# A recurrent network step in three parts: one float32 and two split into bfloat16, with p made by GpSimd and ScalarE

## The diff under test

The chunks form three parts, of 3, 3 and 2. The first is float32, the other two are three-part bfloat16, and each has its own PSUM tile, transpose, sum, addition and tanh. p is kept multiplied by BETA (and so are the forces), so that m is a plain difference: GpSimd makes m, p and their sums, ScalarE makes the products with constants (`way`), and VectorE no longer makes m, p, m_all and p_open. TensorE's loop is over pairs of stages instead of steps. The core of the diff:

```diff
+FIRST = [0, 3, 6, 8]
+SIZE = [FIRST[g + 1] - FIRST[g] for g in range(3)]
...
-    BEFORE = 7
+    BEFORE = 4
...
-            def to_high(s, k, w):
+            def to_group(g, i, k, w):
...
+                cols = SIZE[g] * LANES
...
                 for j in range(J):
+                    mm = eng.matmul(lanes[g][j * LANES:j * LANES + PARTS * B, 0:cols], held,
+                                    parts[w][:, k, at + j * cols:at + (j + 1) * cols],
...
+            with eng.Fori(0, 2 * T) as pair:
+                count = eng.snap(pair + 1)
+                for i in range(2):
+                    eng.wait_ge(act_ready[LOW][i], count)
+                    for k in range(FIRST[MID]):
+                        to_low(i, k)
+                    eng.wait_ge(lanes_turned[MID][i], count)
+                    eng.wait_ge(parts_ready[LOW][i], count)
+                    for k, w in LOW_TO_HIGH:
+                        to_group(MID, i, k, w)
+                    eng.wait_ge(lanes_turned[HIGH][i], count)
                     for k, w in LOW_TO_HIGH[:BEFORE]:
+                        to_group(HIGH, i, k, w)
+                    eng.wait_ge(act_ready[MID][i], count)
+                    for k in range(FIRST[MID], FIRST[HIGH]):
+                        to_low(i, k)
+                    eng.wait_ge(act_ready[HIGH][i], count)
+                    for k in range(FIRST[HIGH], CH):
+                        mm = to_low(i, k)
+                    mm.then_inc(lanes_ready[LOW][i], 1)
+                    eng.wait_ge(parts_ready[MID][i], count)
+                    for k in range(FIRST[MID], FIRST[HIGH]):
+                        for w in range(PARTS):
+                            to_group(MID, i, k, w)
+                    eng.wait_ge(parts_ready[HIGH][i], count)
+                    for k in range(FIRST[HIGH], CH):
+                        for w in range(PARTS):
+                            mm = to_group(MID, i, k, w)
+                    mm.then_inc(lanes_ready[MID][i], 1)
                     for k, w in LOW_TO_HIGH[BEFORE:]:
+                        to_group(HIGH, i, k, w)
+                    for k in range(FIRST[MID], CH):
                         for w in range(PARTS):
+                            mm = to_group(HIGH, i, k, w)
+                    mm.then_inc(lanes_ready[HIGH][i], 1)
...
# ScalarE, third stage
+                make_act(LOW, 2)
+                eng.wait_ge(m3_ready, step)
+                make_way(way3, m3, 2.0 * BETA * K, way3_ready)
+                make_act(MID, 2)
+                make_act(HIGH, 2)
+                make_square(3)
...
# GpSimd, third stage
+                    add(m_twice, m_mid, m_mid, m_twice_ready)
+                    eng.wait_ge(way3_ready, step)
+                    add(p4, p0, way3, p4_ready)
+                    eng.wait_ge(m_twice_ready, step)
+                    add(m_most, m_twice, m0, m_most_ready)
                     eng.wait_ge(p4_ready, step)
+                    subtract(last_force, forced, p4, last_force_ready)
+                    wait_q(2, step)
+                    subtract(m4, Q[3], p4, m4_ready)
...
# VectorE, third stage
+                take_lanes(LOW, 2, second)
                 eng.wait_ge(gain_one_ready, step)
                 eng.wait_ge(gain_two_ready, step)
                 make_end(gain_both, gain_two, 2.0, gain_one, gain_both_ready)
+                add_lanes(LOW, 2, step, second)
+                take_lanes(MID, 2, second)
+                make_rest(LOW, 1, second)
+                sum_parts(MID, 2, second)
+                make_last(LOW, 1, second)
+                add_lanes(MID, 2, step, second)
+                take_lanes(HIGH, 2, second)
                 eng.wait_ge(last_force_ready, step)
                 eng.wait_ge(gain_both_ready, step)
+                make_end(gain_forced, last_force, 0.5 * DT / BETA, gain_both, gain_forced_ready)
+                sum_parts(HIGH, 2, second)
+                make_rest(MID, 1, second)
+                add_lanes(HIGH, 2, step, second)
+                make_last(MID, 1, second)
```

More of the change, by code:

```diff
@@ L40, in build @@
     ROUNDS = T // ROUND
-    G = 2
-    PER = CH // G
     J = P // LANES
-    HALF = 512
-    LOW_TO_HIGH = [(k, w) for k in range(PER) for w in range(PARTS)]
-    BEFORE = 7
-    assert T % ROUND == 0 and N == 2 * HALF and PARTS * B <= LANES and HALF == PER * P
+    WHOLE = SIZE[LOW] * P
+    REST = N - WHOLE
+    LOW_TO_HIGH = [(k, w) for k in range(SIZE[LOW]) for w in range(PARTS)]
+    BEFORE = 4
+    assert T % ROUND == 0 and CH == FIRST[-1] and PARTS * B <= LANES
     ctx = ExitStack()
@@ L66, in build @@
         bias_wide = state("bias_wide")
[L69 to L72, removed]
+        whole = sbuf("whole", [P, CH, WHOLE])
+        parts = [sbuf(f"parts{w}", [P, CH, REST], BF16) for w in range(PARTS)]
+        rows = sbuf("rows", [P, CH, REST])
+        left = sbuf("left", [P, CH, REST])
         act_words = [sbuf(f"act_words{i}", [P, CH, PARTS, B]) for i in range(2)]
@@ L81, in build @@
         p0, p2, p3, p4, p_open = state("p0"), state("p2"), state("p3"), state("p4"), state("p_open")
+        betas = state("betas")
         m0, m2, m3, m4 = state("m0"), state("m2"), state("m3"), state("m4")
-        m_mid, m_most, m_all = state("m_mid"), state("m_most"), state("m_all")
-        forced, force = state("forced"), state("force")
+        way0, way2, way3, way_all = state("way0"), state("way2"), state("way3"), state("way_all")
+        m_mid, m_twice, m_most, m_all = state("m_mid"), state("m_twice"), state("m_most"), state("m_all")
+        scaled, forced, force, last_force = state("scaled"), state("forced"), state("force"), state("last_force")
         ends = [state(f"ends{s}") for s in range(STAGES)]
@@ L109, in build, with by_turn @@
         out_made = sem("out_made")
+        def by_turn(name):
+            return [[sem(f"{name}_{group}{i}") for i in range(2)] for group in ("low", "mid", "high")]
         def by_stage(name):
             return [sem(f"{name}{s}") for s in range(STAGES)]
[L115 to L119, removed]
@@ L150, in _ @@
             eng.dma_start(Q[0][:, :, :], cond).then_inc(cond_loaded, 16)
+            eng.dma_start(bias_col[:, :], bias).then_inc(bias_loaded, 16)
             for k in range(CH):
[L152 to L157, removed]
+                eng.dma_start(rows[:, k, :], coupling[:, k, WHOLE:N]).then_inc(rows_loaded[k], 16)
+            load(0, 0)
+            for k in range(CH):
+                eng.dma_start(whole[:, k, :], coupling[:, k, 0:WHOLE]).then_inc(coupling_loaded, 16)
+            load(1, 1)
             with eng.Fori(0, ROUNDS - 1) as r:
@@ L191, in _ @@
             eng.wait_ge(parts_made, PARTS * CH)
[L192 to L202, removed]
-                    for k, w in LOW_TO_HIGH[:BEFORE]:
[L204 to L208, removed]
+            eng.wait_ge(lanes_turned[LOW][0], 1)
@@ L219, in _ @@
             eng.wait_ge(cond_loaded, 16)
-            for g in range(G):
+            for g in range(3):
                 eng.activation(of_group(act_words[0], g)[:, :, 0, :], of_group(Q[0], g), ACT.Tanh)\
@@ L234, in _, with make_act, make_square @@
                 clips = eng.snap(step + 1)
-                for s in range(STAGES):
-                    after = (s + 1) % STAGES
+                def make_act(g, s):
                     made = U if s == 3 else Q[s + 1]
[L238 to L246, removed]
+                    eng.wait_ge(q_ready[g][s], step)
+                    eng.activation(of_group(act_words[(s + 1) % 2], g)[:, :, 0, :], of_group(made, g), ACT.Tanh)\
+                       .then_inc(act_ready[g][(s + 1) % 2], 1)
+                def make_square(s):
+                    eng.activation(square[s][:, :, :], Q[s][:, :, :], ACT.Square).then_inc(square_ready[s], 1)
+                make_act(LOW, 0)
+                eng.wait_ge(m0_ready, step)
+                make_way(way0, m0, BETA * K, way0_ready)
+                make_act(MID, 0)
+                make_act(HIGH, 0)
+                make_square(1)
+                make_act(LOW, 1)
+                eng.wait_ge(m2_ready, step)
+                make_way(way2, m2, BETA * K, way2_ready)
+                make_act(MID, 1)
+                make_act(HIGH, 1)
+                make_square(2)
+                make_act(LOW, 2)
[4 more added lines that the diff above has]
+                make_square(3)
+                eng.wait_ge(m_all_ready, step)
+                make_way(way_all, m_all, BETA * EPSILON * DT / 6.0, way_all_ready)
+                make_act(LOW, 3)
+                make_act(MID, 3)
+                make_act(HIGH, 3)
+                eng.wait_ge(q_clipped, clips)
+                make_square(0)
         @block.gpsimd
@@ L251, in count, with add, subtract, make_forced @@
                 return value if isinstance(value, int) else eng.snap(value)
[L253 to L265, removed]
+            def add(made, a, b, ready):
```

(171 more changed lines are left out.)

155 lines of the change are left out of this document (58 added, 97 removed).

## The program it belongs to

```python
def _derivative(q, p, drive, coupling, bias):
    i_couple = jnp.tanh(q) @ coupling.T            # (8 x 1024) @ (1024 x 1024)
    dq = q - q ** 3 / 3.0 - p + drive + i_couple + bias
    dp = EPSILON * (q + ALPHA - BETA * p)
    return (dq, dp)
# k1..k4 at q, q + DT/2 k1, q + DT/2 k2, q + DT k3; weights 1, 2, 2, 1; q and p clipped to +-20
q_trace = scan over T=512 of _rk4_step, started with q0 = p0 = cond_2048
return x + q_trace
```

## Baseline

| | |
|---|---|
| median of three runs | 6738.38 us (6736.85 to 6738.66) |
| profiled execution, its own time | 6737.03 us |
| its span in the trace | 6735.2 us |
| granted TensorE clock | full, 9 in every slice |
| PE busy, weight loads busy | 6688.0 us, 6340.8 us |
| VectorE busy | 5540.6 us, 33302 instructions |
| ScalarE busy | 1307.0 us, 6164 instructions |
| GpSimd busy | 1237.3 us, 3588 instructions |

### Profiler output for the unedited kernel

How to read it: one execution, slowest core, us unless ns; L and a number is a source line. 1 busy time by engine, 2 the same in 40 slices (tenths; PEclk the granted TensorE clock), 3 DMA queues, 4 the chain that set the end, 5 groups by cost and what they waited for, 6 DMA issues and landing times.

```text
span 6735.2 us, 720527 instructions
## 1 busy us (share of the span) xinstructions
PE 6688.0 (99%) x327680; PEld 6340.8 (94%) x327680; DVE 5540.6 (82%) x33302; ACT 1307.0 (19%) x6164; POOL 1237.3 (18%) x3588
## 2 busy tenths in 40 slices
PE   8999999999999999999999999999999999999999
PEld 7999999999999999999999999999999999999999
DVE  7888888888888888888888888888888888888888
ACT  2111111111111111111111111111111111111111
POOL 1111111111111111111111111111111111111111
PEclk9999999999999999999999999999999999999999
DMA  0000000000000000000000000000000000000000
GB/s 30 5 5 6 5 5 5 6 5 5 5 5 6 5 5 5 6 5 5 5 5 6 5 5 5 5 6 5 5 5 6 5 5 5 5 6 5 5 5 5
DMA packets 39463, 37.90 MB, mean 6 GB/s; under 512 B 4640, under 2 KB 37408, under 8 KB 39456
## 3 DMA queue, kind: packets, MB, share of 16 engines
q1 hardware_dynamic: 39456, 37.80, 1.8%
HBM read 21.01 MB, written 16.78 MB: 6 GB/s over the span
## 4 chain that ended last, share of the span: by engine, by line
PE 99%; issue 0%; DVE 0%; SPq 0%; DMA 0%; POOL 0%; POOLq 0%
PE lanes L175 59%; PE lanes L184 41%; DMA bias_col<-in_L_cond_bias 0%; DVE parts L328 0%; DVE left L325 0%; SPq L152 0%; SPq L153 0%; SPq L150 0%; POOL last_force L291 0%; POOLq L52 0%; DVE p L389 0%; DVE p L320 0%; DVE turned L362 0%; DVE bias_wide L317 0%
## 5 line engine op out<-in xcount | busy, mean ns | idle before, releaser
L175 PE MATMUL lanes<-whole,act_words 128*8 128x128 f32 x131072 | 4338.2, 273 | 40.6 <-DVE parts L328 27.2
L175 PEld LDWEIGHTS lanes<-whole,act_words 128*8 128x8 f32 x131072 | 3190.2, 89 | 386.4 <-ACT act_words L241 341.5
L184 PE MATMUL lanes<-parts,act_words 128*24 128x128 bf16 x196608 | 3495.9, 219 | 2.4 <-issue 2.4
L184 PEld LDWEIGHTS lanes<-parts,act_words 128*24 128x24 bf16 x196608 | 3197.8, 93 | 3.6 <-issue 2.8
L362 DVE STREAM_TRANSPOSE turned<-lanes 128x128 f32<-128x128 f32 x4096 | 1280.8, 313 | 482.1 <-PE lanes L175 398.8
L241 ACT ACTIVATE act_words<-Q 128x32 f32<-128x32 f32 x3072 | 704.9, 229 | 4004.6 <-DVE Q L381 4004.6
L334 DVE TENSOR_TENSOR act_words<-act_words 128x32 f32<-128x32 f32 x4097 | 873.7, 213 | 533.6 <-ACT act_words L241 520.9
L340 DVE TENSOR_TENSOR act_words<-act_words 128x32 f32<-128x32 f32 x4097 | 738.3, 180 | 0.0
L368 DVE TENSOR_REDUCE current<-turned 128x32 f32<-128x96 f32 x2048 | 543.0, 265 | 0.0
L385 DVE SCALAR_TENSOR_TENSOR m<-p,Q 128x64 f32<-128x64 f32 x2048 | 455.2, 222 | 106.6
L241 ACT ACTIVATE act_words<-U 128x32 f32<-128x32 f32 x1024 | 234.8, 229 | 1404.8 <-DVE U L381 1404.8
(11 more groups left out here) (32 smaller groups left out, 2101.8 us busy)
## 6 DMA issues: line engine op xcount, KB each, us to landing
x_in<-in_x SPq DMA_DIRECT2D x128, 128.0 KB, 2.1
out<-x_out SPq DMA_DIRECT2D x128, 128.0 KB, 1.7
whole<-in_L_cond_coupling SPq DMA_DIRECT2D x8, 256.0 KB, 5.8
rows<-in_L_cond_coupling SPq DMA_DIRECT2D x8, 256.0 KB, 5.9
Q<-in_cond SPq DMA_DIRECT2D x1, 32.0 KB, 1.7
bias_col<-in_L_cond_bias SPq DMA_DIRECT2D x1, 4.0 KB, 6.2
```

Source lines behind the costliest of these rows:

```text
L175: mm = eng.matmul(lanes[0][j * LANES:j * LANES + B, :], act_words[s % 2][:, k, 0, :], whole[:, k, j, :, :].rearrange("p c i -> p (c i)"), ...
L184: mm = eng.matmul(lanes[1][j * LANES:j * LANES + PARTS * B, :], held, parts[w][:, k, j, :, :].rearrange("p c i -> p (c i)"), start=(k, w) ...
```

## Measured

Slower: a run takes 6.6% more time than it did.

The kernel takes 7180.72 us (median of 4 runs, 7179.29 to 7181.59) where it took 6737.66 us: ratio 1.0658, 95% interval 1.0644 to 1.0671. It is slower by 443 us, 0.216 us in each of the 2048 stages. The profiled execution took 7181.59 us, its span 7179.8 us, at full TensorE clock.

What follows compares the result with a forecast made beforehand. The prediction took TensorE's stream as the bound, VectorE second: 3.10 us a stage plus 0.1 for the last_force wait made 3.20, about 6530 us with the start, 8 in 10 between 6150 and 6850; faster 0.68.

Steps and rivals of the forecast that it cites:

- the sum: Whole kernel: 3.10 us a stage plus 0.1 us gives 3.20 us, so about 6530 us with the start.
- The stream: TensorE, each stage: fewer column steps give 3.01 us from 3.12; some 0.1 us may come back for 64-column instructions; 3.10 taken.
- The first tanh: TensorE's weight-load wait, 0.167 us a stage: mostly goes, as about 1.1 us of groups lie behind the early part.
- TensorE's loop ends: TensorE, ends of its loop: the prediction has no term for them.
- VectorE and GpSimd: VectorE as second bound: nearly all fixed cost, 3.0 to 3.25 us a stage; waiting for last_force behind GpSimd additions adds 0.1.
- The stall on last_force: VectorE, third stage: waits behind a ScalarE scaling and GpSimd additions, perhaps 0.4 us a step, 0.1 us a stage.
- The slower outcome: 64-column groups cost as much as 96-column ones and VectorE's extra operations miss their windows: 6860 us; slower given 0.28.

## Review

### Why the prediction was wrong

The kernel became 443 us slower, 6.6%, because the change shortened nothing in TensorE's stream, so that new stalls found nothing to be paid from, and because it brought two kinds of stalls: the ends of TensorE's loop, and waits for VectorE. The forecast was 6530 us, added up from 3.20 us a stage (2048 of them are 6554 us, so the sum itself is some 25 us off); measured are 7180.72 us, 3.506 us a stage.

**The stream: 3.10 us forecast, 3.11 us measured.** This step held, and for its reason. It said that 3.6% fewer column steps (7168 to 6912) save 0.1 us a stage, and that 0.1 us comes back if 64-column matmuls take more than half the time of 128-column ones. A stage without waits takes 3.09 or 3.10 us before and 3.11 us after. In the traces bfloat16 matmuls, each with its weight load, start 13.6 ns apart at 128 columns (kernel before), 10.4 ns at 96 and 8.1 ns at 64. Half of 13.6 is 6.8, so the 96 matmuls of the third part cost 0.13 us a stage more than by columns. Below 64 columns nothing is gained: with 32 columns streamed instead of 64, or with 8 columns of weights instead of 24, the distance stayed 8.1 ns in the long run of them and the kernel moved by 8 us and by less than 1 us. That the time stays with the number of pairs is shown; which piece of the engine sets it isn't. The Trainium skill, "TensorE: Matmul & The Clock Gate", section "Wait — 56ns, not 53.3ns?", gives a floor of about 25 ns between matmul starts; for matmuls in four different column groups these traces show a lower one, 8.1 ns, or 32 ns from one to the next in the same group.

**The first tanh: "the 0.167 us mostly goes".** It went where the sum looked: in two of four stages the first float32 loads follow without a gap. But in the other two stands a loop end.

**The step that failed: TensorE's loop ends, counted as nothing.** The change makes the loop a pair of stages, 1024 ends instead of 512, and puts them behind 64-column matmuls. At each the weight loads now stop for 0.34 or 0.35 us, 0.69 us a step, 353 us over the kernel. At one end of two the tanh of the next stage had long been there, so that all 0.35 us are the loop's. At the other the tanh was late as well: 0.24 us of waiting for it came to light when the loop end was moved away, so the ends alone are about 0.45 us a step, 230 us.

A loop's end isn't that dear everywhere: in the kernel before, where the matmuls ahead of it have 128 columns, 512 more of them cost 18 us, beside a wait for the tanh of 0.15 us that was there anyhow. With the loop turned, so that it begins in the middle of a stage and float32 matmuls stand ahead of its end, one end of two fell from 0.35 to 0.05 us and the kernel took 7044.12 us, 137 us less. That is less than the 230 us: the other end still shows 0.24 us.

The traces show what differs. From the start of the loop's branch, which takes 0.21 us, to the first load of the next pass it is 0.35 us in every one of these kernels. The engine meanwhile takes the loads that were issued ahead of the branch: none after the change (0.35 us show), five in the kernel before (0.20 us), and with the loop turned 12 at one end (0.05 us) and 4 at the other (0.24 us). My reading is that the sequencer gets ahead of the engine only where matmuls are long, and hardly at all where a pair is done in 8.1 ns; at the end that stayed dear, the third part's tanh came only some 0.3 us of work earlier, so that little could be issued ahead. No run tests that. The Trainium skill, "Advanced Engine Details and Errata", section "Engine Queue Depths", gives TensorE a queue of 64. These traces don't show it full at a loop end: when the branch began, at most about 28 instructions (12 loads and 16 matmuls) had still to start.

**VectorE and GpSimd: 0.1 us a stage forecast, 0.21 us measured.** The stall on last_force was seen and nearly sized right: 0.4 us a step forecast, 0.40 us more in that stage, and 166 us (0.32 us a step) came back when VectorE took gain_forced, which waits for last_force, after the third part's addition instead of before its sum. An in-order engine had held up the third part's tanh for a value that was needed only later. What the sum left out are the waits in the first and second stage, 0.45 us a step together, for splittings of the tanh into its bfloat16 parts that VectorE made too late; this is read from the trace. VectorE has 75 operations a step instead of 65 and is busy 6195.1 us instead of 5540.6, though it lost the work on p: narrower operations cost hardly less. And the work given to GpSimd isn't free for VectorE: a splitting of 128x24 takes 0.31 us beside a GpSimd addition and 0.17 us without one.

With both changes taken together, gain_forced later on VectorE and the loop turned on TensorE, the kernel takes 6871.48 us: the two causes are 309 of the 443 us by experiment. For the remaining 134 us its trace shows one loop end at 0.24 us a step, a splitting late by 0.17 us beside a GpSimd addition, and a fourth stage of 3.48 us, where a run of 140 loads takes 0.20 us longer than where nothing waits and VectorE is busy for 3.09 us. That part is read from the trace and wasn't taken out by a run.

The terms as measured, 3.11 + 0.17 (loop ends, 0.06 of it the late tanh beneath one of them) + 0.21, give 3.49 us of the 3.506. So of the 0.31 us a stage that the forecast was short, 0.17 lie at the loop ends (0.11 by the ends alone) and 0.11 in the waits that VectorE's term left out. The slower outcome that the prediction named, 3.35 us a stage, had 64-column groups at the price of 96-column ones, which isn't so (8.1 against 10.4 ns a matmul), and VectorE late, which is; the loop ends stand in neither sum.

### What to carry to other kernels

Before work is cut into narrower pieces, count instructions as well as columns, on TensorE and on VectorE: here 3.6% fewer column steps were worth nothing, since a 64-column matmul with its weight load took 8.1 ns and not half of the 13.6 ns of 128 columns. Put a loop's end on TensorE behind its longest instructions and away from waits, and look at the weight loads' idle time there, since a loop end that cost 0.035 us in one kernel showed as 0.35 us in the next. On an engine that works in order, place the instruction that waits for a slow partner after everything that others are waiting for.

### What the runs showed of the hardware

- Matmuls in four column groups side by side, each with its own weight load, started 13.6 ns apart at 128 columns, 10.4 ns at 96 and 8.1 ns at 64. At 32 columns, or with 8 columns of weights instead of 24, it was 8.1 ns still.
- A loop end on TensorE took 0.35 us from its branch to the next load in all these kernels, and showed as 0.35, 0.24, 0.20 and 0.05 us by how many loads were left to start when the branch began (0, 4, 5 and 12). Of the 0.20 us in the kernel before, 0.15 us lay beside a wait for the tanh.
- A 128x24 splitting on VectorE took 0.31 us beside a GpSimd addition of two tiles and 0.17 us without one. The Trainium skill, "SBUF — State Buffer", section "SBUF: two separate sides", says that VectorE operations with two SBUF inputs and GpSimd operations that read SBUF exclude each other on a shared port. The direction agrees; that one waits for the whole of the other isn't shown, since the two overlapped for 0.26 us and the splitting lost 0.14 us.
